# A graph attention layer: softmax weights in PSUM, and the overflow clamp ahead of the exponential

## The edit

The clamp no longer cuts exp(z) at 1e9 in SBUF; it cuts z at 20.7, reading z from PSUM and writing SBUF, and the exponential then works on the clamped z in SBUF. The softmax weights are exponentiated twice: into PSUM, where the message product now reads them, and into the rows of `s_buf`, where the matmul that accumulates the sums reads them. For this some ranges in one PSUM bank are laid out anew; the weights' exponentials, the message product, one scan and one small matmul stand at other places in the order of their engines.

```diff
--- before.py
+++ after.py
@@ -26,6 +26,7 @@
 STEP = 2.0 ** 90
 NO_NODE = 1 << 14
 E_MAX = 1.0e9
+Z_MAX = 20.7
 EPS = 1e-5
 
 
@@ -241,8 +242,9 @@
         lt_ps = pm[:, 2, 0:P]
         tcol_ps = pm[:, 2, P:P + 2 * TILES + 1]
         pen_ps = pm[:, 3, 0:P + 1]
-        carry_ps = pm[:, 3, P + 4:P + 6]
-        turned_ps = pm[:, 3, 2 * P:3 * P]
+        carry_ps = pm[:, 3, P + 2:P + 4]
+        turned_ps = pm[:, 3, P + 4:2 * P + 4]
+        p_ps = pm[:, 3, 2 * P + 4:2 * P + 4 + TILES * HEADS]
 
         g_logit_ps = z_ps[:, 0]
         g_dst_ps = z_ps[:, 1, 0, 0:P]
@@ -753,8 +755,16 @@
                                            scale=-1.0).then_inc(r_done, 1)
 
                     if i.exists:
-                        act.wait_ge(z_done, i.count(GROUPS, g + 1))
-                        act.activation(e_buf[:, par, :, 0:cols], z_ps[:, par, :, 0:cols], ACT.Exp).then_inc(exp_done, 1)
+                        act.wait_ge(cut_done, i.count(GROUPS, g + 1))
+                        act.activation(e_buf[:, par, :, 0:cols], e_buf[:, par, :, 0:cols], ACT.Exp).then_inc(exp_done, 1)
+
+                    b = i.shift(-2)
+                    if g == 0 and b.exists:
+                        act.wait_ge(turned_done, b.count(1, 1))
+                        act.activation(p_ps, turned_ps[:, 0:TILES * HEADS], ACT.Exp)
+                        act.activation(s_buf[:, b.buf, :, D:ROW],
+                                       turned_ps[:, 0:TILES * HEADS].rearrange("p (j h) -> p j h", h=HEADS),
+                                       ACT.Exp).then_inc(p_done, 1)
 
                     j, h = behind(i, g, -2)
                     if j.exists:
@@ -763,7 +773,7 @@
                         act.activation(selT[:, par, 0:w], selT_ps[:, 0:w], ACT.Copy).then_inc(selT_done, 1)
 
                     if i.exists:
-                        act.wait_ge(cut_done, i.count(GROUPS, g + 1))
+                        act.wait_ge(exp_done, i.count(GROUPS, g + 1))
                         act.activation(e_buf[:, par, :, 0:cols], e_buf[:, par, :, 0:cols], ACT.Square,
                                        bias=1.0).then_inc(sq_done, 1)
 
@@ -779,13 +789,6 @@
                     if g == 0 and b.exists:
                         act.wait_ge(lnv_done, b.count(1, 1))
                         act.activation(rs0[:, :], lnv[:, :], ACT.Exp, scale=-0.5).then_inc(rs0_done, 1)
-
-                    b = i.shift(-2)
-                    if g == 0 and b.exists:
-                        act.wait_ge(turned_done, b.count(1, 1))
-                        act.activation(s_buf[:, b.buf, :, D:ROW],
-                                       turned_ps[:, 0:TILES * HEADS].rearrange("p (j h) -> p j h", h=HEADS),
-                                       ACT.Exp).then_inc(p_done, 1)
 
                 def body(i):
                     for g in range(GROUPS):
@@ -926,20 +929,19 @@
                         last.then_inc(selT_tr, 1)
 
                     b = i.shift(-1)
-                    if g == 1 and b.exists:
-                        pe.wait_ge(steps_in[b.half], b.half_uses(32))
-                        if b.positive(1):
-                            pe.wait_ge(p_done, b.count(1))
-                        pe.sem_inc(pe_passed, 1)
-                        pe.matmul(pen_ps, rep[:, :], steps[:, b.half, :], start=True, stop=True).then_inc(pen_done, 1)
                     if g == 3 and b.exists:
                         pe.wait_ge(scan_done, b.count(1, 1))
                         pe.matmul(carry_ps[:, 0:1], from_before[:, :], fwd[:, P - 1:P], start=True, stop=True)
                         pe.matmul(carry_ps[:, 1:2], from_after[:, :], bwd[:, 0:1], start=True,
                                   stop=True).then_inc(carry_done, 1)
-                    b = i.shift(-2)
+                    b, a = i.shift(-2), i.shift(-1)
                     if g == 0 and b.exists:
                         pe.wait_ge(diff_done, b.count(1, 1))
+                    if g == 0 and a.exists:
+                        pe.wait_ge(steps_in[a.half], a.half_uses(32))
+                        pe.sem_inc(pe_passed, 1)
+                        pe.matmul(pen_ps, rep[:, :], steps[:, a.half, :], start=True, stop=True).then_inc(pen_done, 1)
+                    if g == 0 and b.exists:
                         pe.transpose(turned_ps, diff[:, :], ident[:, :]).then_inc(turned_done, 1)
 
                     j, h = behind(i, g, 10)
@@ -1135,8 +1137,8 @@
                         mish(j, h, 1 - par, 1)
 
                     if i.exists:
-                        dve.wait_ge(exp_done, i.count(GROUPS, g + 1))
-                        dve.tensor_scalar(e_buf[:, par, :, 0:cols], e_buf[:, par, :, 0:cols], E_MAX, None,
+                        dve.wait_ge(z_done, i.count(GROUPS, g + 1))
+                        dve.tensor_scalar(e_buf[:, par, :, 0:cols], z_ps[:, par, :, 0:cols], Z_MAX, None,
                                           ALU.min).then_inc(cut_done, 1)
 
                     if g == 1 and third.exists:
@@ -1168,13 +1170,18 @@
                                                      ALU.is_equal)
                         last.then_inc(sel_done, 1)
 
-                    j, h = behind(i, g, 9)
+                    if g == 3 and before.exists:
+                        dve.wait_ge(carry_done, before.count(1, 1))
+                        dve.tensor_tensor_scan(fwd2[:, :], pen_ps[:, 0:P], logit[:, :], carry_ps[:, 0:1],
+                                               ALU.add, ALU.max).then_inc(fwd2_done, 1)
+
+                    j, h = behind(i, g, 8)
                     if j.exists:
                         dve.wait_ge(p_done, j.count(1, 1))
-                        held = s_buf[:, j.buf, h:TILES:GROUPS, :]
-                        sent = held[:, :, 0:D].rearrange("p j (h c) -> p j h c", h=HEADS)
-                        dve.tensor_tensor(sent, sent, held[:, :, D:ROW][:, :, :, None].broadcast_to(
-                            [P, width(h), HEADS, HD]), ALU.mult).then_inc(msg_done, 1)
+                        sent = s_buf[:, j.buf, h:TILES:GROUPS, 0:D].rearrange("p j (h c) -> p j h c", h=HEADS)
+                        weights = p_ps.rearrange("p (j h) -> p j h", h=HEADS)[:, h:TILES:GROUPS, :]
+                        dve.tensor_tensor(sent, sent, weights[:, :, :, None].broadcast_to([P, width(h), HEADS, HD]),
+                                          ALU.mult).then_inc(msg_done, 1)
 
                     if g == 1 and third.exists:
                         dve.wait_ge(rden_done, third.count(1, 1))
@@ -1194,10 +1201,6 @@
                         dve.tensor_tensor_scan(fwd[:, :], pen_ps[:, 0:P], logit[:, :], -BIG, ALU.add, ALU.max)
                         dve.tensor_tensor_scan(bwd[:, ::-1], pen_ps[:, 1:P + 1][:, ::-1], logit[:, ::-1], -BIG,
                                                ALU.add, ALU.max).then_inc(scan_done, 1)
-                    if g == 3 and before.exists:
-                        dve.wait_ge(carry_done, before.count(1, 1))
-                        dve.tensor_tensor_scan(fwd2[:, :], pen_ps[:, 0:P], logit[:, :], carry_ps[:, 0:1],
-                                               ALU.add, ALU.max).then_inc(fwd2_done, 1)
                     if g == 3 and coming.exists:
                         dve.wait_ge(lt_done, i.count(1, 4))
                         dve.tensor_scalar(dl[:, coming.buf, :], tcol[:, 0:TILES], tcol[:, 2 * TILES:2 * TILES + 1], None,
```

## What the kernel has to compute

```python
sent = jnp.einsum('ed,dhk->ehk', nodes[senders], Wi) + bi
recv = jnp.einsum('ed,dhk->ehk', nodes[receivers], Wj) + bj
x = mish(sent + recv)                       # mish(z) = z * tanh(softplus(z))
logits = jnp.einsum('ehk,k->eh', x, a_w) + a_b
maxs = segment_max(logits, receivers)
unnorm = jnp.exp(logits - maxs[receivers])
weights = unnorm / segment_sum(unnorm, receivers)[receivers]
out = segment_sum(sent * weights[:, :, None], receivers)
result = layernorm(nodes + out.reshape(n, -1))
```

## Where the time went without the edit

| | |
|---|---|
| median of 3 runs | 2611.11 us (2608.65 to 2613.18) |
| the profiled execution | 2610.05 us, span 2608.4 us |
| mean granted TensorE clock | 0.988 of full speed |
| TensorE (PE) busy | 2324.3 us, 89% |
| VectorE (DVE) busy | 2146.3 us, 82% |
| ScalarE (ACT) busy | 2054.6 us, 79% |
| GpSimd (POOL) busy | 1960.2 us, 75% |
| chain of waits that ended last | POOL 50%, issue 22%, PE 11%, DVE 9%, DMA 4%, ACT 2% |

### One profiled run, no edit

How to read it: one execution, slowest core, us unless ns; L and a number is a source line. 1 busy time by engine, 2 the same in 40 slices (tenths; PEclk the granted TensorE clock), 3 DMA queues, 4 the chain that set the end, 5 groups by cost and what they waited for, 6 DMA issues and landing times.

```text
span 2608.4 us, 61128 instructions
## 1 busy us (share of the span) xinstructions
PE 2324.3 (89%) x17807; PEld 1758.5 (67%) x17807; DVE 2146.3 (82%) x5603; ACT 2054.6 (79%) x3301; POOL 1960.2 (75%) x1829
## 2 busy tenths in 40 slices
PE   3996899899989899999899989998999899989997
PEld 2775666676666666666676667666766676667665
DVE  4885788888888888888888888888888888888886
ACT  1444988888888888888888888888888888888884
POOL 2666777777777777777777777777777777777772
PEclk8998999999999999999999999999999999999999
DMA  6886443433333333434333334333334334333431
GB/s 178 287 297 209 119 117 116 119 114 116 115 114 117 114 114 114 117 115 117 114 116 116 115 116 114 117 116 116 115 115 117 117 114 116 116 116 114 119 108 49
DMA packets 167573, 330.18 MB, mean 127 GB/s; under 512 B 46331, under 2 KB 92001, under 8 KB 167378
## 3 DMA queue, kind: packets, MB, share of 16 engines
q0 software_dynamic: 90208, 252.28, 32.0%
q1 hardware_dynamic: 77202, 76.35, 10.1%
HBM read 273.42 MB, written 56.64 MB: 127 GB/s over the span
## 4 chain that ended last, share of the span: by engine, by line
POOL 50%; issue 22%; PE 11%; DVE 9%; DMA 4%; ACT 2%; POOLq 1%; DVEq 0%; SPq 0%; ACTq 0%
POOL s_buf L657 50%; PE z_ps L848 4%; PE pm L951 3%; DMA s_buf<-sent_rows,src_i 2%; DVE s_buf L1176 2%; DVE sel L1167 1%; DVE h_buf L1112 1%; DVE e_buf L1139 1%; PE pm L903 1%; DMA received_rows<-rhl 1%; PE z_ps L888 1%; ACT e_buf L767 1%; PE pm L924 1%; PE z_ps L891 1%; PE z_ps L857 1%
## 5 line engine op out<-in xcount | busy, mean ns | idle before, releaser
L657 POOL DMA_INDIRECT s_buf<-sent_rows,src_i x1605 | 1841.0, 1147 | 495.8 <-issue 483.7
L951 PE MATMUL pm<-s_buf,sel 128*128 128x264 f32 x3210 | 807.3, 393 | 4.2 <-DVE y L1181 4.0
L1112 DVE SCALAR_TENSOR_TENSOR h_buf<-e_buf,z_ps 128x512 f32<-128x512 f32 (+1 forms) x856 | 537.0, 649 | 229.2 <-ACT e_buf L752 164.9
L951 PEld LDWEIGHTS pm<-s_buf,sel 128*128 128x128 f32 x3210 | 576.9, 190 | 96.4 <-DVE s_buf L1176 5.4
L888 PE MATMUL z_ps<-ident,s_buf 128*128 128x128 f32 x3210 | 503.8, 277 | 140.9 <-DMA s_buf<-sent_rows,src_i 94.9
L767 ACT ACTIVATE e_buf<-e_buf 128x1024 f32<-128x1024 f32 (+1 forms) x428 | 430.1, 1005 | 233.8 <-DVE e_buf L1139 229.0
L891 PE MATMUL z_ps<-selT,r_buf 128*128 128x512 f32 (+1 forms) x1712 | 587.1, 424 | 0.0
L888 PEld LDWEIGHTS z_ps<-ident,s_buf 128*128 128x128 f32 x3210 | 387.7, 141 | 295.6 <-issue 185.6
L1176 DVE TENSOR_TENSOR s_buf<-s_buf 128x1024 f32<-128x1024 f32 (+1 forms) x428 | 489.9, 1145 | 0.0
L752 ACT ACTIVATE e_buf<-e_buf 128x512 f32<-128x512 f32 (+1 forms) x856 | 468.1, 596 | 6.9
L757 ACT ACTIVATE e_buf<-z_ps 128x1024 f32<-128x1024 f32 (+1 forms) x428 | 411.1, 960 | 78.4 <-PE z_ps L891 78.0
(11 more groups left out here) (107 smaller groups left out, 1465.0 us busy)
## 6 DMA issues: line engine op xcount, KB each, us to landing
r_buf<-received_rows SPq DMA_DIRECT2D x107, 256.0 KB
s_buf<-sent_rows,src_i POOLq DMA_INDIRECT x1605
received_rows<-rhl POOLq DMA_DIRECT2D x98, 256.0 KB, 3.3
x_buf<-in_x_dram SPq DMA_DIRECT2D x106, 128.0 KB, 2.1
out_dram<-y_buf SPq DMA_DIRECT2D x106, 128.0 KB
sent_rows<-sr POOLq DMA_DIRECT2D x98, 128.0 KB, 3.1
xt<-in_x_dram SPq DMA_DIRECT2D x97, 128.0 KB, 3.5
sel<-dst_padded POOLq DMA_DIRECT2D x3, 781.5 KB, 5.9
```

The lines of the kernel that those rows point to most:

```text
L657: pool.indirect_dma_start(out=s_buf[:, k, t, 0:D], out_offset=None, in_=s_dram, in_offset=bass.IndirectOffsetOnAxis(ap=src_i[:, k, t:t + 1 ...
L951: last = pe.matmul(acc_ps, sel[:, j.buf, t, :], s_buf[:, j.buf, t, :], start=t == 0, stop=h == GROUPS - 1 and t + GROUPS >= TILES)
L1112: dve.scalar_tensor_tensor(h_buf[:, par, hf, 0:w], e_buf[:, par, hf, 0:w], 0.5, z_ps[:, par, hf, 0:w], ALU.subtract, ALU.mult).then_inc(h_ ...
```

## Timing with the edit

The kernel now needs 22.3% more time.

The kernel after the change takes 3194.16 us (median of 4 runs, 3193.36 to 3195.05) against 2611.36 us before (median of 4 runs, the three of the table above and one more): 1.2233 times the time, 95% interval 1.2212 to 1.2254, slower.

The account below looks back on a forecast made before the run. The prediction took a closed loop between ScalarE and VectorE as the bound: seven members sum to 2758.7 us, with 271.6 us outside 3030 us, plus some 130 us of small items 3160 us; range 3030 to 3300 us.

Parts of the forecast that it names:

- the loop: ScalarE and VectorE, every slot: negative exponentials, half product, clamp and exponential were to form one closed serial chain, 2758.7 us.
- the seven members of the loop: Negative exponentials 468.1 us, half the half products 268.5, clamp 489.9, exponential 430.1, selector copy 243.3, square 430.1, logarithm 428.7.
- 271.6 us outside the loop: Part of the span outside GpSimd's stream of gathers and gaps before the change, added to the 2758.7 us.
- about 130 us: Estimate for small ScalarE instructions, the second exponential of the weights, handovers between engines and the turn of the loop.
- The gathers' gain: On GpSimd, gathers may stop being stretched by the message product, 0.94 us against a mean of 1.147, off the path.
- a quiet moment: On GpSimd, when a gather was taken to run unstretched, at 0.94 us against a mean of 1.147 us.
- The rival's price: Clamp early, loop hidden, gathers set the end: 332 us less, about 2280 us; chance of faster by over 0.2%: 0.06.

## Looking back

### Why the prediction was right

**Main cause.** The clamp was put between two ScalarE instructions and, on VectorE, behind a product that needs the first of the two. So ScalarE's negative exponentials of one slot, VectorE's second half product and clamp, and ScalarE's exponential of the next slot run one after the other, where the product used to run under the exponential. ScalarE stands still 921.9 us ahead of the exponential, 2.15 us in each of the 428 slots (921.9/428); a half product of 0.65 us and a clamp of 1.15 us fill most of that. ScalarE's idle time in the whole span grew by 583.2 us, and the span by 583.8 us. With the clamp alone put back the kernel took 2522.6 us; with the clamp alone changed in the kernel before it took 3175.0 us; with the clamp as it is in the change but ahead of the half products on VectorE, 2559.9 us. The order closes the loop, and the loop is the loss.

**The sum of the loop.** The prediction added the seven members of the loop over all slots and came to 2758.7 us, each member's duration taken from the kernel before. After the change they are 468.8 + 539.1/2 + 492.2 + 430.1 + 236.7 + 426.6 + 428.9 = 2752.9 us. The one member without a measured duration, the clamp out of PSUM, had been taken as long as the message product, a VectorE pass of the same width: 489.9 us against 492.2 measured.

**The rest of the span.** The prediction set 271.6 us outside the loop and about 130 us for small ScalarE instructions, handovers and turns of the program loop: 401.6 us. The trace leaves 3192.2 - 2752.9 = 439.3 us. These 38 us, less the 6 by which the loop's members came out shorter, are the distance between 3160 us and the span. From the start of the first exponential, at 246.5 us, to the end of the last logarithm, at 3156.9 us, the loop takes 2910.4 us. So 281.8 us lie outside it, and 157.5 us inside it go beyond the seven members.

The size of this last term was near, its make-up was not. ScalarE is busy 1975.6 us in the loop, small instructions included (163 us by themselves); that is less than its five members add up to, 1991.1 us, as neighbouring instructions overlap in the trace. What comes on top stands on VectorE: between the end of the second negative exponential and the start of the second half product lie 170.6 us in all. Of these, 58.5 us fall into 22 slots, one in sixteen, where VectorE turns the program loop, and 89.8 us into the two slots of each window in which instructions of the layer norm stand between the half products. Apart from the turns, this delay was no term of the prediction; that the whole, 157.5 us, came out near the 130 us is luck.

**The gathers' gain lies off the path.** The prediction held that the gathers would speed up and that this would give nothing. They fell from a mean of 1147 ns to 948, from 1841.0 to 1522.1 us in total, and GpSimd spent the 319 us, and more, waiting: its idle time ahead of the gathers rose from 495.8 to 1365.5 us, 922.5 us of it until TensorE had used up a buffer. The 0.94 us came from one gather that the prediction called a quiet moment; VectorE's clamp ran under it from 1216.22 to 1216.94 us, so it was quiet of message products only, and the figure held all the same. Once the loop is open there is a gain: with the weights in PSUM and the old clamp the kernel took 2522.6 us, 84 us less than before, and GpSimd's share of the chain that ended last fell from 50% to 1%. How much of the 84 us comes from shorter gathers and how much from the moved instructions, no run separates.

**The rival's price was too low.** The strongest way to a faster kernel was told as: if the clamp came early enough, the gathers would set the end, at about 2280 us. The run with the clamp ahead of the half products comes nearest to that case: ScalarE idled 302.0 us ahead of the exponential, against 312.2 us ahead of the exponential and the square before. It took 2559.9 us, 280 us more than the price. Its gathers did reach 948 ns, but GpSimd waited 250.3 us for TensorE on top (5.2 us before). Behind the gathers stood TensorE, busy 2300.3 us, and VectorE, busy 2316.1 us, of a span of 2560.7 us. The price was wrong in taking a cheaper leading engine for a cheaper kernel: 2280 us is less than TensorE's busy time in the kernel before, 2324.3 us.

### What to carry to other kernels

Before an operation changes sides of another engine's instruction, follow the program order on both engines: if A waits for B, and B stands behind work that waits for what A did just before, the two have become one serial loop, and its members' durations before the change already give most of its price: 2758.7 us here, against 2752.9 us for the same members after and 2910.4 us for the loop. Most of the rest is what else the engine in the middle has to do between them. One move in the order of one engine, the clamp ahead of that work, took 634 us off the changed kernel. When one engine is relieved, the gain ends at the next fullest engine, so read its busy time before the relief is counted.

### What the runs showed of the hardware

**VectorE passes that work from SBUF to SBUF stretch the gathers.** In the kernel before, a gather beside a message product, and the next one without (timeline, start and duration in us):

```profile
...
1194.84 1.21 DVE L1176 TENSOR_TENSOR s_buf<-s_buf 128x1024 f32<-128x1024 f32 x1
1194.92 1.96 POOL L657 DMA_INDIRECT s_buf<-sent_rows,src_i  x1 [0.30 <-issue]
...
1197.18 0.94 POOL L657 DMA_INDIRECT s_buf<-sent_rows,src_i  x1 [0.30 <-issue]
...
```

The one lasts 1.96 us, the other 0.94. The longest of all 1605 gathers is 1977 ns before; with the weights in PSUM and the clamp in SBUF it is 1444 ns (mean 997), and with both reading PSUM, as in the change, 1036 ns (mean 948). Taken by what VectorE does at the time, the gathers that meet a message product and no clamp took 1416 ns in the mean before (539 gathers) and 953 ns with the weights in PSUM (518, kernel after); those that meet a clamp and no product took 1107 ns with the clamp in SBUF and the weights in PSUM (416) and 945 ns with both in PSUM (526, kernel after). In all five kernels the gathers that meet neither took 947 to 961 ns. So both passes stretch gathers, the message product by more.

The Trainium skill, "SBUF — State Buffer", section "Who interferes with whom", says that a VectorE instruction with two SBUF inputs contends with a GpSimd instruction that reads SBUF, and that one with at most one SBUF input, outside the two-port modes, does not contend. The message product agrees (1416 and 953 ns). The clamp has one SBUF input and stretched gathers all the same; whether it ran in one of those modes, no run shows.

**The clamp out of PSUM is slower by two thirds.** The clamp takes 1150 ns out of PSUM (kernel after, L1141) and 697 ns out of SBUF (kernel before, L1139), each a mean over the same 428 slots of 4 or 3 tiles (1024 or 768 elements per partition). The line from the page before:

```profile
...
L1139 DVE TENSOR_SCALAR e_buf<-e_buf 128x1024 f32<-128x1024 f32 (+1 forms) x428 | 298.1, 697 | 43.5 <-ACT e_buf L757 42.9
...
```

The Trainium skill, "VectorE: DVE Perf Modes", section "Why PSUM operands drop a tier", states that fp32 from PSUM runs at the single rate; the two means agree with that.

**TensorE's clock fell.** Busy time and granted clock by stretch in the kernel after (start and end us, length, busy us and count of PE, PEld, DVE, ACT, POOL; PEclk; DMA share; GB/s):

```profile
...
core 0: us, PE busy (x) PEld busy (x) DVE busy (x) ACT busy (x) POOL busy (x), PEclk, DMA share, GB/s
...
1503.00:1506.80 3.80, 0.06 (x1) 0.00 (x0) 2.64 (x10) 3.75 (x7) 1.61 (x2) 1.00 0.62 195
1506.80:1508.10 1.30, 1.22 (x19) 1.02 (x20) 0.72 (x2) 1.07 (x3) 0.00 (x0) 0.78 0.00 0
1508.10:1511.60 3.50, 3.50 (x13) 2.77 (x12) 3.50 (x9) 1.44 (x3) 0.00 (x0) 0.59 0.11 37
1511.60:1514.20 2.60, 2.60 (x34) 2.12 (x32) 1.42 (x3) 2.54 (x4) 1.50 (x2) 1.00 0.08 17
...
```

TensorE has next to nothing to do from 1503.0 to 1506.8, where it waits for a copy on ScalarE. Then it works, at first granted 0.78 of full speed in the mean of the stretch and from 1508.1 on 0.59, both between its levels of 1.2 and 2.4 GHz, and is back at 1.00 from 1511.6. The clamp waited for TensorE's z only 5.6 us in the whole span, and ScalarE's selector copy 2.1 us, so these stretches hardly held the loop. The mean clock is 0.925 with the clamp alone changed in the kernel before, 0.975 with the clamp alone put back, and 0.987 with the clamp ahead of the half products. So it is lowest in the two kernels with the closed loop, which fits a fall that follows from the loop; no run kept the loop at the old clock.
